# Projection units two to a PSUM slot, and a reordered first stage, in an attention and feed-forward layer on eight cores

### What does this kernel compute?

```python
x = x + attn(_layernorm(x))          # x: (4, 4096, 1024)
x = x + ffn(_layernorm(x))

# attn, d = 1024, g = 8 heads of h = 128
q = (hidden_states @ Wq + bq).reshape(b, n, g, h)      # k and v in the same way
scores = jnp.einsum('bngh,bmgh->bnmg', q, k) / sqrt(d)
probs = softmax(scores, axis=-1)                       # over the heads
ctx = jnp.einsum('bnmg,bmgh->bngh', probs, v).reshape(b, n, d)

# ffn
xr, xk = mu_r * x + (1 - mu_r) * x_prev, mu_k * x + (1 - mu_k) * x_prev
out = sigmoid(xr @ W_r.T) * (square(relu(xk @ W_k.T)) @ W_v.T)
```

### Which lines change?

Two neighbouring units become a pair, `(kind, c, p)`, that takes one PSUM slot: unit 2p in its first bank and 2p + 1 in its second. TensorE signals both halves, and ScalarE drains the first while the second is being made. In attention a pair stands behind every second iteration of the first block and behind one of four in the second and third; the reciprocal moves ahead of the pair's drain. The three projection weights are laid out by the host so that a half is one run of 16 KB to a partition. The first stage loads x, the first half of the key weights, x, and then the rest, takes the mini tile (16 rows) early, and makes keys by halves of the weights. The first two query slices are copied by VectorE from `qse` to `qsl`; the mini queries are stored from GpSimd, and an Exp and a Ln on one column stand at the beginning of ScalarE's program.

```diff
-    early = [("V", c, i) for c in (0, 1) for i in range(8)]
+    early = [("V", c, p) for c in (0, 1) for p in range(4)]
     ...
     for n, u in enumerate(early):
-        after.setdefault(n, []).append(u)
+        after[2 * n + 1] = u
     for blk in (1, 2):
         c0 = 2 * blk + 2
-        late = [(kind, c, i) for kind in "KV" for c in (c0, c0 + 1) for i in range(8)]
+        late = [(kind, c, p) for kind in "KV" for c in (c0, c0 + 1) for p in range(4)]
         for n, u in enumerate(late):
-            after.setdefault(72 * blk + 4 * (n // 2) + 1 + n % 2, []).append(u)
+            after[72 * blk + 4 * n + 1] = u
 ...
-    start = [("T", t) for t in range(4)] + [("K", 0, i) for i in range(8)]
-    start += [("T", t) for t in range(4, 8)] + [("K", 1, i) for i in range(8)] + [("G", 0)]
-    start += [("Q", 0, i) for i in range(8)] + [("G", 1), ("Q", 1, 0), ("Q", 1, 1), ("GG", 0), ("GG", 1)]
-    start += [("Q", 1, i) for i in range(2, 6)] + [("O",), ("Q", 1, 6), ("Q", 1, 7), ("T", 8), ("QM",)]
+    start = [("T", t) for t in range(4)] + [("K", 0, 0), ("K", 0, 1)] + [("T", t) for t in range(4, 9)]
+    start += [("K", 1, 0), ("K", 1, 1), ("K", 0, 2), ("K", 0, 3), ("K", 1, 2), ("K", 1, 3), ("G", 0)]
+    start += [("Q", 0, p) for p in range(4)] + [("G", 1), ("QM",), ("Q", 1, 0), ("GG", 0), ("GG", 1)]
+    start += [("Q", 1, 1), ("O",), ("Q", 1, 2), ("Q", 1, 3)]
 ...
+        def pair(kind, c, p):
+            b = begin((kind, c, p))
+            inputs_ready(c)
+            unit(kind, c, 2 * p, b).then_inc(s_half, 1)
+            unit(kind, c, 2 * p + 1, b + 1).then_inc(s_fill, 1)
 ...
             if hf == 0 and kk == 0:
-                e.wait_ge(d_ql[s % 2], 16 * (s // 2 + 1))
+                if s < 2:
+                    e.wait_ge(s_qc, 8)
+                else:
+                    e.wait_ge(d_ql[s % 2], 16 * (s // 2))
 ...
+        def pair_evict(kind, c, p):
+            b = 2 * (use[kind, c, p] % 2)
+            e.wait_ge(s_half, pair_no[kind, c, p] + 1)
+            r = unit_evict(kind, c, 2 * p, b)
+            if kind == "Q":
+                r.then_inc(s_qh, 1)
+            drain_of((kind, c, p))
+            unit_evict(kind, c, 2 * p + 1, b + 1).then_inc(s_dr, 1)
+
+        cast_after = {("T", 3): 0, ("T", 8): 1, ("K", 0, 3): 2, ("K", 1, 3): 3, ("Q", 0, 1): 4, ("Q", 0, 3): 5}
+        e.wait_ge(s_one, 2)
+        e.activation(warm[:, 0:1], epsb[:], AF.Exp)
+        e.activation(warm[:, 1:2], epsb[:], AF.Ln)
 ...
-                if j == 2 and b >= 1 and n not in after:
+                if j == 2 and b >= 1 and n - 1 not in after:
                     recip(b - 1)
                 exps(n, 1)
                 if j == 1 and b >= 1:
                     log_den(b - 1)
-                if j == 2 and b >= 1 and n in after:
-                    recip(b - 1)
-                for u in after.get(n, []):
-                    unit_evict(*u)
+                    if n in after:
+                        recip(b - 1)
+                if n in after:
+                    pair_evict(*after[n])
 ...
+        def copy_query(i):
+            if i % 2 == 0:
+                e.wait_ge(s_qh, i // 2 + 1)
+            else:
+                e.wait_ge(s_dr, use["Q", 0, i // 2] + 1)
+            e.tensor_copy(ap(qsl, i * W, [[GW, 2], [1, W]]), ap(qse[i], 0, [[W, 2], [1, W]])).then_inc(s_qc, 1)
 ...
+        e.wait_ge(s_dr, use["QM",] + 1)                       # GpSimd
+            e.dma_start(bass.AP(qd, 2048, [[NH * NQ, 128], [NQ, 8], [1, 4]]),
+                        ap(qsm, 0, [[4, 8], [1, 4]])).then_inc(d_qm, 16)
 ...
-            e.dma_start(ap(stage[k], 0, [[512, 8], [1, 512]]),
-                        w.ap().rearrange("(cj p) d -> p cj d", p=128)[:, :, (k % 2) * 512:(k % 2) * 512 + 512]
-                        ).then_inc(d_w[k], 16)
+            e.dma_start(stage[k][:], w.ap()[(k % 2) * 128:(k % 2) * 128 + 128, :]).then_inc(d_w[k], 16)
 ...
         load_half(0)
-        load_half(1)
         for t in range(4, 8):
             e.dma_start(xs[t][:], x_rows[t * 128:(t + 1) * 128, :]).then_inc(d_xs[t], 16)
+        e.dma_start(xt[0][0:16, :], x_rows[2048:2064, :]).then_inc(d_mini, 16)
+        load_half(1)
         load_half(2)
         load_half(3)
-        e.dma_start(xt[0][0:16, :], x_rows[2048:2064, :]).then_inc(d_mini, 16)
 ...
-        load_q(0)
-        load_q(1)
-        e.wait_ge(s_dr, use["QM",] + 1)
-        with nc.allow_non_contiguous_dma(reason="eight bytes a head, once"):
-            e.dma_start(bass.AP(qd, 2048, [[NH * NQ, 128], [NQ, 8], [1, 4]]),
-                        ap(qsm, 0, [[4, 8], [1, 4]])).then_inc(d_qm, 16)
         e.wait_ge(s_xn, 9)
         load_x(8)
```

More of the change, by code:

```diff
@@ L55, in unit_plan @@
     after = {}
-    early = [("V", c, i) for c in (0, 1) for i in range(8)]
-    early += [("Q", c, i) for c in (2, 3) for i in range(8)]
-    early += [("K", c, i) for c in (2, 3) for i in range(8)]
-    early += [("V", c, i) for c in (2, 3) for i in range(8)]
+    early = [("V", c, p) for c in (0, 1) for p in range(4)]
+    early += [("Q", c, p) for c in (2, 3) for p in range(4)]
+    early += [("K", c, p) for c in (2, 3) for p in range(4)]
+    early += [("V", c, p) for c in (2, 3) for p in range(4)]
     for n, u in enumerate(early):
-        after.setdefault(n, []).append(u)
+        after[2 * n + 1] = u
     for blk in (1, 2):
         c0 = 2 * blk + 2
-        late = [(kind, c, i) for kind in "KV" for c in (c0, c0 + 1) for i in range(8)]
+        late = [(kind, c, p) for kind in "KV" for c in (c0, c0 + 1) for p in range(4)]
         for n, u in enumerate(late):
-            after.setdefault(72 * blk + 4 * (n // 2) + 1 + n % 2, []).append(u)
+            after[72 * blk + 4 * n + 1] = u
     return after
@@ L77, in build_nc @@
     x_h = nc.dram_tensor("x", [T, D], F32, kind="ExternalInput")
-    wq_h = nc.dram_tensor("wq", [D, D], F32, kind="ExternalInput")
-    wk_h = nc.dram_tensor("wk", [D, D], F32, kind="ExternalInput")
-    wv_h = nc.dram_tensor("wv", [D, D], F32, kind="ExternalInput")
+    wq_h = nc.dram_tensor("wq", [256, 4096], F32, kind="ExternalInput")
+    wk_h = nc.dram_tensor("wk", [256, 4096], F32, kind="ExternalInput")
+    wv_h = nc.dram_tensor("wv", [256, 4096], F32, kind="ExternalInput")
     wf_h = [nc.dram_tensor(n, [D, D], F32, kind="ExternalInput") for n in ("wkT", "wrT", "wvT")]
@@ L122, in build_nc @@
     flag = const("flag", 8, I32)
+    warm = const("warm", 2, F32)
+    qsm = const("qsm", 8 * 4, BF16)
     kT = [at("kT%d" % i, NH * 1024, BF16, KV0 + 32768 * i) for i in range(2)]
@@ L133, in build_nc @@
     bvz = at("bvz", D, BF16, BVZ0)
-    qsl = [at("qsl%d" % i, GW, BF16, QSL0 + 3648 * i) for i in range(2)]
+    qsl = at("qsl", 2 * GW, BF16, QSL0)
     rr = [at("rr%d" % i, 4 * W, BF16, RR0 + 1824 * i) for i in range(2)]
@@ L148, in build_nc @@
     qse = [at("qse%d" % i, 512, BF16, EG0 + 32768 + 1024 * i) for i in range(8)]
-    qsm = at("qsm", 8 * 4, BF16, EG0 + 43520)
     bvhi = at("bvhi", D, BF16, EG0 + 40960)
@@ L208, in build_nc @@
     s_bz, s_fr, s_pw, s_flag = sem("bvz"), sem("fr"), sem("pow"), sem("flag")
-    s_fill, s_dr = sem("filled"), sem("drained")
+    s_fill, s_dr, s_half = sem("filled"), sem("drained"), sem("halffilled")
+    s_qh, s_qc = sem("queryhalf"), sem("querycopy")
     s_cx, s_gd = sem("ctx"), sem("guard")
@@ L227, in build_nc @@
     for n in range(NIT):
-        stream += [("S", n, 0), ("S", n, 1)] + after.get(n, [])
+        stream += [("S", n, 0), ("S", n, 1)] + ([after[n]] if n in after else [])
     use = {key: u for u, key in enumerate(stream)}
+    pair_no = {key: k for k, key in enumerate(key for key in stream if key[0] in "KQV" and len(key) == 3)}
     last_of_chunk = {}
@@ L299, in inputs_ready, with unit @@
                 e.wait_ge(d_tr[c % 2], 64 * (c // 2))
-        def unit(kind, c, i):
-            b = begin((kind, c, i))
-            inputs_ready(c)
+        def unit(kind, c, i, b):
             x = xnT[c % 2]
@@ L320, in unit @@
                                  x[:, cj * 512:cj * 512 + 512], start=(cj == 0), stop=(cj == 7))
-            r.then_inc(s_fill, 1)
+            return r
+        def pair(kind, c, p):
[3 more added lines that the diff above has]
+            unit(kind, c, 2 * p + 1, b + 1).then_inc(s_fill, 1)
         def mini_queries():
@@ L372, in pe_program @@
             else:
-                unit(*key)
+                pair(*key)
         def scores(n, hf):
@@ L379, in scores @@
             if hf == 0 and kk == 0:
-                e.wait_ge(d_ql[s % 2], 16 * (s // 2 + 1))
+                if s < 2:
+                    e.wait_ge(s_qc, 8)
+                else:
+                    e.wait_ge(d_ql[s % 2], 16 * (s // 2))
                 if s % NSL == 0:
-                    e.wait_ge(s_dr, use["K", 2 * blk + 1, 7] + 1)
+                    e.wait_ge(s_dr, use["K", 2 * blk + 1, 3] + 1)
             for g in range(hf * 4, hf * 4 + 4):
@@ L385, in scores @@
```

(75 more changed lines are left out.)

### Where does the old version spend its time?

One profiled execution on the slowest core, in us unless ns is written; L12 is line 12 of the kernel. 1 busy time (PEld: TensorE's weight loads), 2 busy tenths in 40 slices (PEclk: granted clock), 3 DMA queues, 4 the chain that ended last, 5 costly groups with the idle time before them and its releaser, 6 DMA issues.

```text
span 1312.8 us, 23401 instructions; the slowest of 8 cores (1298.4 to 1312.8 us)
## 1 busy us (share of the span) xinstructions
PE 1058.9 (81%) x7530; PEld 698.9 (53%) x7530; DVE 871.3 (66%) x909; ACT 901.7 (69%) x1188; POOL 58.5 (4%) x96
## 2 busy tenths in 40 slices
PE   4894786788888889988788889977777755898998
PEld 2352343455555556566556666665556644555654
DVE  4410465455557987778896777698799966666673
ACT  2452564667766888888888888898799934445542
POOL 1001000000000000000000000000000010000000
PEclk9896998999999999999999999998899977999999
DMA  8844245621115446438796543258746361334411
GB/s 275 259 45 54 30 111 108 119 64 44 44 44 105 127 106 75 90 74 144 116 135 108 60 81 66 44 87 178 144 87 152 60 153 33 97 97 129 137 57 65
DMA packets 119447, 131.34 MB, mean 100 GB/s; under 512 B 83408, under 2 KB 96848, under 8 KB 119136
## 3 DMA queue, kind: packets, MB, share of 16 engines
q1 hardware_dynamic: 115056, 98.30, 34.3%
q0 software_dynamic: 4272, 31.51, 13.4%
HBM read 83.58 MB, written 52.50 MB: 104 GB/s over the span
## 4 chain that ended last, share of the span: by engine, by line
PE 48%; ACT 16%; DVE 13%; issue 11%; DMA 8%; SPq 3%; ACTq 0%; DVEq 0%; POOL 0%; POOLq 0%
PE ps L319 13%; PE ps L385 8%; PE ps L312 8%; PE ps L403 7%; ACT eg L598 7%; PE ps L480 4%; DMA qsl<-qd 3%; DMA xt<-x 3%; DVE eg L861 2%; ACT kT L530 2%; PE ps L469 2%; PE ps L458 2%; DVE xr L956 2%; SPq L1116 2%; DVE xk L949 2%
## 5 line engine op out<-in xcount | busy, mean ns | idle before, releaser
L598 ACT ACTIVATE eg<-ps 128x912 bf16<-128x912 f32 x576 | 519.5, 931 | 18.3 <-PE ps L385 10.5
L385 PE MATMUL ps<-qsl,kT 128*128 128x228 bf16 x2304 | 320.7, 264 | 114.0 <-ACT eg L598 55.5
L861 DVE TENSOR_TENSOR eg<-eg,rr 128x3648 bf16<-128x3648 bf16 x144 | 295.4, 2053 | 87.9 <-ACT rr L609 87.9
L385 PEld LDWEIGHTS ps<-qsl,kT 128*128 128x128 bf16 x2304 | 201.7, 98 | 223.1 <-issue 181.5
L403 PE MATMUL ps<-eg,vN 128*128 128x228 bf16 x2304 | 309.7, 265 | 2.7 <-DVE cxo L870 2.7
L403 PEld LDWEIGHTS ps<-eg,vN 128*128 128x128 bf16 x2304 | 227.4, 99 | 11.9 <-issue 3.2
L844 DVE TENSOR_TENSOR d<-eg 128x1824 bf16<-128x1824 bf16 x144 | 158.9, 1104 | 83.9 <-ACT eg L598 83.6
L319 PE MATMUL ps<-xnT,wk 128*128 128x512 bf16 x512 | 126.0, 395 | 27.5 <-ACT eg L598 14.4
L312 PE MATMUL ps<-wv,xnT 128*128 128x512 bf16 x512 | 125.0, 388 | 0.0
L319 PEld LDWEIGHTS ps<-xnT,wk 128*128 128x128 bf16 x512 | 48.2, 100 | 92.3 <-issue 47.9
L533 ACT ACTIVATE vN<-ps 128x512 bf16<-128x512 f32 x64 | 38.2, 597 | 73.1 <-PE ps L312 73.0
(11 more groups left out here) (96 smaller groups left out, 836.3 us busy)
## 6 DMA issues: line engine op xcount, KB each, us to landing
ctxd<-cxo POOLq DMA_DIRECT2D x27, 912.0 KB, 8.4
qsl<-qd SPq DMA_DIRECT2D x36, 456.0 KB, 7.1
xt<-x SPq DMA_DIRECT2D x24, 512.0 KB, 4.9
x<-x SPq DMA_DIRECT2D x17, 512.0 KB, 6.2
ctxd<-cxo SPq DMA_DIRECT2D x9, 912.0 KB, 6.2
out<-x SPq DMA_DIRECT2D x16, 512.0 KB, 2.9
cxi<-ctxd SPq DMA_DIRECT2D x9, 512.0 KB
xs<-x SPq DMA_DIRECT2D x8, 512.0 KB, 11.3
```

Of the source, the lines that this page charges most:

```text
L385: r = e.matmul(ps[:, o:o + W], kT[blk % 2][:, g * 1024 + kk * 128:g * 1024 + kk * 128 + 128], qsl[s % 2][:, g * W:(g + 1) * W], start=True ...
L598: e.activation(eg[(n // 2) % RING][:, o:o + 4 * W], psap((u % 2) * 1024, [[512, 2], [1, 2 * W]]), AF.Exp, scale=1.0 / 32.0).then_inc(s_dr, 1)
L861: e.tensor_tensor(dst, dst, ap(rr[b % 2], h * 2 * W, [[W, 2], [0, 8], [1, W]]), op=OP.mult).then_inc(s_pr, 1)
```

### How long did it take before?

| | before |
|---|---|
| time, median of 3 runs | 1310.42 us (1309.72 to 1317.51) |
| the profiled execution: its time, its span | 1314.34 us, 1312.8 us |
| span by core | 1298.4 to 1312.8 us |
| granted TensorE clock by core | 0.955 to 0.961 |
| busy: TensorE, VectorE, ScalarE, GpSimd | 81%, 66%, 69%, 4% |
| chain that ended last, by engine | PE 48%, ACT 16%, DVE 13%, issue 11%, DMA 8%, SPq 3% |
| HBM traffic over the span | 104 GB/s |

### Did it help?

The edit saved 2.9% of the run time.

The changed kernel takes 0.9707 of the time before, with a 95% interval of 0.9673 to 0.9740: **1272.34 and 1277.21 us, against 1309.72 to 1317.51 us**.

A forecast was written before the change was run, and what follows sets the result against it. The prediction took the query handover through DRAM to bound the start, and the order of PSUM slots to pace attention. Start 22, first block 8, later blocks 16 and stores 4 gave 50 us off 1310: 1262 us, range 1240 to 1290.

The forecast's parts named there:

- The sum: Whole kernel: 22 + 8 + 16 + 4 = 50 us off 1310, so 1262 us with a little lost again.
- The start: Before attention: first two query slices copied within SBUF, without the DRAM round trip, and tighter loads and projections save 22 us.
- The handover of queries through DRAM: Before attention: first query slices go to DRAM and back, leaving TensorE idle 14.99 us; removing this saves 15 us.
- 7 us of those 22: Before attention: estimated further saving from a tighter order of loads and projections, about 7 us.
- The pace of the first block: First attention block: pairs halve PSUM slot handovers, credited 0.25 us for each of 32 pairs, 8 us.
- half as many handovers of PSUM slots: First attention block: the reason given for the 8 us credit, as the order of PSUM slots sets the pace.
- The later blocks: Second and third blocks: logarithm and reciprocal fill ScalarE while TensorE makes the pair; 0.5 us for each of 32 pairs, 16 us.
- The danger named: Attention: pairs starve ScalarE, the 64 pairs cost 0.5 us more each, about 1322 us; chance of slower 0.03.
- Waits for query stores: Query stores hold the chain, 11.93 us in one wait; storing pairs should shorten such waits by some 4 us.

### Why was the prediction right in direction and range, and mis-sized at the start?

The main cause of the shorter time: **two units stand one behind the other, with the reciprocal done meanwhile.** The iterations of attention give some 31 of the 42.0 us (mean over the cores, by stretches of iterations). With the new first stage alone the kernel took 0.9948 of the time before; with the whole change it took 0.9707.

- **The sum.** 50 us were predicted (22 for the start, 8 for the pace of the first block, 16 for the later blocks, 4 for waits on query stores), a time of 1262 us, range 1240 to 1290. Measured were 1272.34 and 1277.21 us. That the sum came so near is in part luck: the start and the later blocks gave 16.5 us less than credited, the first block with its query stores 8.6 us more (20.6 in place of 12).
- **The start, predicted 22 us: measured 10.6 us in the mean of the cores, 4.3 us between the two profiled slowest cores** (first exponential at 126.3 and 122.0 us). This is the step that failed. The handover of queries through DRAM did go: first scores 16.4 us earlier in the mean. But the step took the wait that ended last for the only one. Behind the check on the norms of the weights, the flag, ScalarE branches, and then stands 3.8 to 10.9 us by core before its next instruction. Before the change this wait stood beside the query load and cost little: ScalarE went on at most 0.8 us after the first scores were ready. It shows in both directions: with the branch left out of the changed kernel the first exponential comes at 110.7 us in the mean in place of 115.0, and the kernel takes 0.9614 of the time before in place of 0.9707; with the branch left out of the kernel before it comes no earlier (126.5 us against 125.6). The wait differs from run to run: in the four other runs with the new first stage and the branch it was 3.0 to 12.0 us by core, and the first exponential came only 3.4 to 5.9 us earlier than before the change.
- **7 us of those 22 for the tighter order of loads and projections** were an estimate with no row behind it. On the slowest core before, the last matmuls of the first stage ended at 108.8 us; after the change the last projection gave way to the first scores at 107.24 us, some 1.5 us earlier. The first weights, in runs of 16 KB in place of 2 KB, were cast from 19.52 us on in place of 20.14, and the first projection began at 22.67 in place of 22.73 us.
- **The pace of the first block, predicted 0.25 us for a pair: measured about 0.55**, since iterations 32 to 64 fell from 136.4 to 127.6 us with 16 pairs. (Iterations 0 to 16, with eight pairs, fell by 1.0 us only; why, no run shows.) The credit left out the reciprocal, which moved in this block too: with pairs and the reciprocal left where it was, iterations 32 to 64 took 132.2 us, 0.26 us less for each pair, and the move gives the other 0.29. The reason given, half as many handovers of PSUM slots, falls: with each unit of a pair in a slot of its own, as many handovers as before, the kernel took 0.971 of the time before, as with the shared slot for which the change is named. What is left, by the order of the program, is that the second unit is made while the first is drained, and that the next scores no longer wait for a drain after every unit.
- **The later blocks, predicted 16 us: measured 10.9.** The reason given, that logarithm and reciprocal fill ScalarE while TensorE works on the pair, is borne out: with pairs and the reciprocal left where it was, these two blocks took 399.3 us, more than the 391.6 before and the 380.7 of the change, and the whole kernel lost most of its gain (0.9908). The reciprocal moved without the pairs was no better: 401.9 us. The four iterations that were read for this credit, 11.52 us, were quicker than the mean of four over the iterations with units in these blocks, 12.2 us; the change brought that to 11.9.
- **The danger named, that a pair starves ScalarE**, is real in the later blocks: it is those 7.6 us over before, 0.24 us for each of 32 pairs, where 0.5 us were feared. In the change as it was made, the reciprocal fills the gap.
- **Waits for query stores, predicted 4 us less**: borne out in size. In the chain that ended last the stores hold 14.86 us on the slowest core, 19.84 us before (15.1 and 20.0 us in the mean of the cores), although ScalarE itself stands before them as long as it did, 11 us in the mean. Iterations 16 to 32 fell by 10.8 us; taking off eight pairs at 0.55 us leaves some 6.4, an estimate. That it is the pairs and not the new start is shown: with single units and the new start the same iterations took 80.7 us, against 78.0 before.

### What carries over to other kernels?

A wait that ended last may hide another that ended just before it; ahead of pricing its removal, look at what the other engines wait for in the same stretch, a branch with its instruction fetch among them, whose wait the profile can only call "issue". Putting two producers' units together pays if the consumer has work of its own to put into that time, and that work has to be moved there too: each of the two moves alone lost time in this kernel's later blocks, and in its first block the pair alone gave half of what both gave. Whether the two share a buffer slot is a question of its own, here one with no effect.

### What was not expected of the hardware?

- The branch on ScalarE, run while the DMA engines were busy, held it for 3.8 to 10.9 us by core after the change. Before it, the next instruction came 13.1 to 21.4 us behind the branch, on six cores after the scores that it also needed. The packets of instructions are few (two in 10.8 us on the slowest core) and short (0.31 and 0.35 us), but the first began 8.5 us behind the branch. That they queue behind the query stores and loads is likely, since that stretch had the queue of hardware transfers at 92.4% of the engines' time; it was not tested by moving those transfers.
- A table load of 1.28 us came back behind the branch although an Exp and a Ln had been run at the start of the program; with the branch left out it was not there, neither in the changed kernel nor in the kernel before, which has no such Exp and Ln.
